# Graph attention on one core: half of the identity products on ScalarE, and small maxima and sums between other VectorE work

**Trace summary.** One profiled execution on the slowest core, in us unless ns is written; L12 is line 12 of the kernel. 1 busy time (PEld: TensorE's weight loads), 2 busy tenths in 40 slices (PEclk: granted clock), 3 DMA queues, 4 the chain that ended last, 5 costly groups with the idle time before them and its releaser, 6 DMA issues. The chain is left out here.

```text
span 31693.4 us, 502595 instructions
## 1 busy us (share of the span) xinstructions
PE 24023.2 (76%) x109314; PEld 18516.8 (58%) x109315; DVE 24254.7 (77%) x32783; ACT 18078.1 (57%) x66055; POOL 18898.2 (60%) x21357
## 2 busy tenths in 40 slices
PE   0000000788666888998979999999999999999999
PEld 0000000444222675444448888888888888888888
DVE  6700001788899765666669999999999999999999
ACT  0000000455333563333339998998998998998998
POOL 0177775577566103777766666665665665665665
PEclk9999999655899877999989999999999999999999
DMA  2011112788211103778779999998999999998998
GB/s 88 8 23 23 23 23 86 235 257 258 38 25 25 19 19 121 260 260 250 260 213 356 356 353 336 356 356 326 356 356 334 356 356 334 356 356 327 356 356 320
DMA packets 2447167, 7224.57 MB, mean 228 GB/s; under 512 B 1370586, under 2 KB 1861242, under 8 KB 2025116
## 3 DMA queue, kind: packets, MB, share of 16 engines
q1 hardware_dynamic: 1642732, 6302.75, 53.8%
q0 software_dynamic: 694720, 730.46, 10.1%
q10 hardware_dynamic: 109680, 190.99, 1.6%
HBM read 6075.15 MB, written 1147.36 MB: 228 GB/s over the span
## 5 line engine op out<-in xcount | busy, mean ns | idle before, releaser
L1680 POOL DMA_INDIRECT e_got<-round_table,e_index x9696 | 9185.7, 947 | 5349.5 <-ACT e_weight L1730 2615.4
L1851 DVE TENSOR_TENSOR e_weight<-e_weight,e_wide 128x2048 f32<-128x2048 f32 x7272 | 9709.9, 1390 | 175.5 <-DMA e_weight<-edge_weights 92.9
L1781 PE MATMUL e_node<-e_weight,e_hot 128*128 128x256 f32 x38784 | 9011.3, 386 | 113.4 <-DVE e_weight L1851 113.3
L1730 ACT ACTIVATE e_weight<-e_weight,e_got 128x32 f32<-128x32 f32 x38784 | 8452.1, 306 | 121.0 <-DMA e_weight<-edge_weights 121.0
L1781 PEld LDWEIGHTS e_node<-e_weight,e_hot 128*128 128x128 f32 x38784 | 7215.1, 191 | 1005.1 <-issue 116.2
L1781 PE MATMUL e_wide<-e_weight,e_hot 128*128 128x256 f32 x19392 | 4580.9, 379 | 0.0
L1781 PEld LDWEIGHTS e_wide<-e_weight,e_hot 128*128 128x128 f32 x19392 | 3684.5, 190 | 501.0
L656 PE MATMUL t_turned<-ident,t_group 128*32 128x128 f32 x49 | 11.7, 417 | 5123.1 <-POOL t_group L647 5123.1
L713 POOL DMA_INDIRECT g_got<-second_table,g_index x3232 | 3067.1, 949 | 932.2 <-issue 740.1
L490 ACT ACTIVATE harm_t<-harm_t 128x101 f32<-128x101 f32 x16 | 6.1, 383 | 5599.9 <-DVE harm_t L519 5353.4
L1507 PE MATMUL g_weight_ps<-w,g_hidden 128*128 128x512 f32 x6464 | 3025.2, 611 | 189.6 <-DVE g_weight L1548 172.8
(11 more groups left out here) (274 smaller groups left out, 32873.3 us busy)
## 6 DMA issues: line engine op xcount, KB each, us to landing
e_weight<-edge_weights SPq DMA_DIRECT2D x2424, 2048.0 KB
edge_weights<-g_weight SPq DMA_DIRECT2D x808, 1024.0 KB
e_got<-round_table,e_index POOLq DMA_INDIRECT x9696
edge_hidden<-h_hidden ACTq DMA_DIRECT2D x404, 256.0 KB, 4.0
g_hidden<-edge_hidden SPq DMA_DIRECT2D x808, 128.0 KB
g_got<-second_table,g_index POOLq DMA_INDIRECT x3232
edges_by_src<-pad ACTq DMA_DIRECT2D x16, 2020.0 KB, 34.9
edges_by_dst<-pad ACTq DMA_DIRECT2D x16, 2020.0 KB, 49.3
```

What stands on the lines that cost most here:

```text
L1680: g_.indirect_dma_start(got[q][:, u, :], None, k.round_table, bass.IndirectOffsetOnAxis(ap=index[q // 2][:, at:at + 1], axis=0)).then_inc( ...
L1730: half = a_.activation(w, w, ACT.Copy, scale=got[q][:, V - 1, f:f + 1])
L1781: last = t_.matmul(into, hot[q][:, u, :], weight[q][:, u, m * FOLD:(m + 1) * FOLD], start=m == 0, stop=m == 3)
L1851: v.tensor_tensor(w, w, x, ALU.mult).then_inc(done, 1)
```

**Timings so far.**

| | before |
|---|---|
| median of 3 executions | 31,703.37 us (31,686.55 to 31,710.04) |
| profiled execution, its own time | 31,695.21 us |
| its span | 31,693.4 us |
| busy in the span: PE / DVE / ACT / POOL | 76% / 77% / 57% / 60% |
| maxima, 8082 to 10,477 us (2395 us), busy us: PE / DVE / ACT / POOL | 1673.3 / 2164.9 / 762.8 / 1568.1, granted clock 0.96 |
| attention, 10,484 to 12,102 us (1618 us), busy us: PE / DVE / ACT / POOL | 1387.4 / 1083.1 / 1031.5 / 0.0, granted clock 0.78 |

**Reference program.**

```python
hp = jnp.einsum('nf,hfo->hno', h, w)
a_src = jnp.einsum('hnf,f->hn', hp, w_src)
a_dst = jnp.einsum('hnf,f->hn', hp, w_dst)
e = a_src[:, src] + a_dst[:, dst] + fc_b[0]
e = jax.nn.leaky_relu(e, negative_slope=0.2)
seg_max = jax.ops.segment_max(e.T, src, num_segments=n)
e = jnp.exp(e - seg_max.T[:, src])
seg_sum = jax.ops.segment_sum(e.T, src, num_segments=n)
att = e / seg_sum.T[:, src]
msg = att[:, :, None] * hp[:, dst, :]
agg = jax.vmap(lambda m: jax.ops.segment_sum(m, src, num_segments=n))(msg)
out = agg.mean(axis=0) + bias
```

**Modification.** In the stage of the maxima the second half of the products with the identity (tiles 2 and 3 of a chunk) is made by ScalarE, as eight copies of the identity with a scale per partition, instead of one VectorE multiply. The semaphore `diag_made` becomes one for each half, and ScalarE marks one chunk ahead of its copies. VectorE's four maxima into `most` no longer stand all behind the second reduction: the first stands between the product and the second reduction. In the attention stage additions into `pooled` and weighings alternate tile by tile, the addition first, where the four weighings stood before the four additions. In both the wait for the previous accumulation now stands ahead of the next one, not behind each.

```diff
--- before.py
+++ after.py
@@ -956,7 +956,8 @@
         copied, passed, started, ident_made = (sem(f"m_{n}") for n in ("copied", "passed", "started", "ident_made"))
         landed, base = k.landed, k.landed_base
         stored = [sem(f"m_stored{q}") for q in range(Q)]
-        near, made, shifted, diag_made, spread_s, taken, kept = (sem(f"m_{n}") for n in ("near", "made", "shifted", "diag_made", "spread", "taken", "kept"))
+        near, made, shifted, spread_s, taken, kept = (sem(f"m_{n}") for n in ("near", "made", "shifted", "spread", "taken", "kept"))
+        diag_made = [sem(f"m_diag_made{h}") for h in range(PAIRS)]
         block = ctx.enter_context(nc.Block())
 
         @block.sync
@@ -979,13 +980,37 @@
         @block.scalar
         def _(act):
             nc.scalar.activation(ident_ps[:, 0:P], k.ident[:, :], ACT.Copy).then_inc(ident_made, 1)
-            with act.Fori(0, k.TURNS) as i:
+
+            def mark(i, q):
+
+                c = i * Q + q
+                act.wait_ge(spread_s, c * PAIRS + PAIRS)
+                one_hot_away(k, s, c, hot[q], near)
+                act.wait_ge(near, c + 1)
+                one_hot_of(k, hot[q]).then_inc(made, 1)
+
+            def spread(i, q):
+
+                c, h = i * Q + q, PAIRS - 1
+                act.wait_ge(shifted, c + (Q + 1))
+                act.wait_ge(spread_s, c * PAIRS + (Q - 1) * PAIRS)
+                for u in range(HALF):
+                    for head in range(HEADS):
+                        last = nc.scalar.activation(diag[q % 2 * PAIRS + h][:, u, head, :], k.ident[:, :], ACT.Copy,
+                                                    scale=moved[:, q % 2, h * HALF + u, head:head + 1])
+                last.then_inc(diag_made[h], 1)
+
+            def turn(i, last=False):
                 for q in range(Q):
-                    c = i * Q + q
-                    act.wait_ge(spread_s, c * PAIRS + PAIRS)
-                    one_hot_away(k, s, c, hot[q], near)
-                    act.wait_ge(near, c + 1)
-                    one_hot_of(k, hot[q]).then_inc(made, 1)
+                    spread(i, q)
+                    if not (last and q == Q - 1):
+                        mark(*((i, q + 1) if q < Q - 1 else (i + 1, 0)))
+
+            act.sem_inc(diag_made[1], 2)
+            mark(0, 0)
+            with act.Fori(0, k.TURNS - 1) as i:
+                turn(i)
+            turn(k.TURNS - 1, last=True)
 
         @block.tensor
         def _(pe):
@@ -995,7 +1020,7 @@
                     c = i * Q + q
                     pe.wait_ge(made, c + 1)
                     for h in range(PAIRS):
-                        pe.wait_ge(diag_made, c * PAIRS + (h + 1))
+                        pe.wait_ge(diag_made[h], c + (h * 2 + 1))
                         pe.wait_ge(taken, c * PAIRS + (h + 1))
                         for u in range(HALF):
                             last = nc.tensor.matmul(spread_ps[h][:, u, :], hot[q][:, h * HALF + u, :],
@@ -1008,14 +1033,15 @@
             wide = [P, HALF * HEADS, P]
 
             def shift(i, q):
+                dve.wait_ge(diag_made[1], i * Q + (q + 1))
                 v.tensor_scalar(moved[:, q % 2, :, :], got[q][:, :, D:F], k.least[:, 0:1], None, ALU.add).then_inc(shifted, 1)
 
-            def spread(i, q, h):
+            def spread(i, q):
                 dve.wait_ge(shifted, i * Q + (Q + q + 1))
-                v.tensor_tensor(diag[q % 2 * PAIRS + h][:, :, :, :].rearrange("p u h e -> p (u h) e"),
+                v.tensor_tensor(diag[q % 2 * PAIRS][:, :, :, :].rearrange("p u h e -> p (u h) e"),
                                 ident_ps[:, 0:P].unsqueeze(1).to_broadcast(wide),
-                                moved[:, q % 2, h * HALF:(h + 1) * HALF, :].rearrange("p u h -> p (u h)").unsqueeze(2).to_broadcast(wide),
-                                ALU.mult).then_inc(diag_made, 1)
+                                moved[:, q % 2, 0:HALF, :].rearrange("p u h -> p (u h)").unsqueeze(2).to_broadcast(wide),
+                                ALU.mult).then_inc(diag_made[0], 1)
 
             def take(i, q, h):
                 c = i * Q + q
@@ -1023,39 +1049,44 @@
                 v.tensor_reduce(best[q % 2][:, h * HALF * HEADS:(h + 1) * HALF * HEADS],
                                 spread_ps[h][:, :, :].rearrange("p u (h e) -> p (u h) e", h=HEADS), AXX, ALU.max).then_inc(taken, 1)
 
-            def keep(i, q):
+            def keep(i, q, at, u):
 
                 c = i * Q + q
-                at = blocks_of(k, dve, s, c)
-                dve.wait_ge(taken, c * PAIRS + 2 * PAIRS)
-                for u in range(U):
-                    to = k.most[:, bass.ds(at[u], 1), :].rearrange("p a h -> p (a h)")
-                    v.tensor_tensor(to, to, best[q % 2][:, u * HEADS:(u + 1) * HEADS], ALU.max).then_inc(kept, 1)
-                    dve.wait_ge(kept, c * U + (u + 1))
+                to = k.most[:, bass.ds(at[u], 1), :].rearrange("p a h -> p (a h)")
+                dve.wait_ge(taken, c * PAIRS + (PAIRS + u // HALF + 1))
+                dve.wait_ge(kept, c * U + (u + 1))
+                v.tensor_tensor(to, to, best[q % 2][:, u * HEADS:(u + 1) * HEADS], ALU.max).then_inc(kept, 1)
+
+            def finish(i, q, between=None):
+
+                at = blocks_of(k, dve, s, i * Q + q)
+                take(i, q, 0)
+                if between:
+                    spread(*between)
+                keep(i, q, at, 0)
+                take(i, q, 1)
+                for u in range(1, U):
+                    keep(i, q, at, u)
 
             def turn(i, first=False):
 
                 for q in range(Q):
-                    before = (i, q - 1) if q >= 1 else (i - 1, Q - 1)
-                    some = q >= 1 or not first
                     dve.wait_ge(landed[q], i * (16 * U) + (base + 16 * U))
                     shift(i, q)
-                    for h in range(PAIRS):
-                        if some:
-                            take(*before, h)
-                        spread(i, q, h)
-                    if some:
-                        keep(*before)
+                    if q >= 1 or not first:
+                        finish(*((i, q - 1) if q >= 1 else (i - 1, Q - 1)), between=(i, q))
+                    else:
+                        spread(i, q)
 
             dve.sem_inc(taken, PAIRS)
             dve.sem_inc(shifted, Q)
+            dve.sem_inc(kept, 1)
             dve.wait_ge(ident_made, 1)
             turn(0, first=True)
             with dve.Fori(1, k.TURNS) as i:
                 turn(i)
-            for h in range(PAIRS):
-                take(k.TURNS - 1, Q - 1, h)
-            keep(k.TURNS - 1, Q - 1)
+            finish(k.TURNS - 1, Q - 1)
+            dve.wait_ge(kept, k.TURNS * Q * U + 1)
     k.landed_base += 1 * k.TURNS * 16 * U
 
 
@@ -1227,52 +1258,57 @@
                 step(v.tensor_scalar(z, z, 0.0, None, ALU.min))
                 dve.sem_inc(scored, 1)
 
-            def weigh(i, q):
+            def weigh(i, q, u):
+
+                dve.wait_ge(powered, i * Q + (q + 3))
+                p, f = load[q], got[q]
+                wide = [P, HEADS, D]
+                return v.tensor_tensor(p[:, u, 0:HEADS * D].rearrange("p (h f) -> p h f", h=HEADS),
+                                       f[:, u, 0:D].unsqueeze(1).to_broadcast(wide),
+                                       p[:, u, HEADS * D:W].unsqueeze(2).to_broadcast(wide), ALU.mult)
+
+            def add(i, q, at, u):
 
                 c = i * Q + q
-                dve.wait_ge(powered, c + 3)
-                p, f = load[q], got[q]
+                dve.wait_ge(reached, c + (Q + 1))
+                dve.wait_ge(summed, c * U + (u + 1))
+                to = k.pooled[:, bass.ds(at[u], 1), :].rearrange("p a w -> p (a w)")
+                v.tensor_tensor(to, to, sums[q % 2][:, u, 0:W], ALU.add).then_inc(summed, 1)
+
+            def finish(added_one=None, weighed_one=None):
+
+                if added_one:
+                    at = blocks_of(k, dve, s, added_one[0] * Q + added_one[1])
                 for u in range(U):
-                    wide = [P, HEADS, D]
-                    last = v.tensor_tensor(p[:, u, 0:HEADS * D].rearrange("p (h f) -> p h f", h=HEADS),
-                                           f[:, u, 0:D].unsqueeze(1).to_broadcast(wide),
-                                           p[:, u, HEADS * D:W].unsqueeze(2).to_broadcast(wide), ALU.mult)
-                last.then_inc(loaded, 1)
-
-            def add(i, q):
-
-                c = i * Q + q
-                step = Steps(dve, summed, c * U)
-                at = blocks_of(k, dve, s, c)
-                dve.wait_ge(reached, c + (Q + 1))
-                for u in range(U):
-                    to = k.pooled[:, bass.ds(at[u], 1), :].rearrange("p a w -> p (a w)")
-                    step(v.tensor_tensor(to, to, sums[q % 2][:, u, 0:W], ALU.add))
-                dve.sem_inc(added, 1)
+                    if added_one:
+                        add(*added_one, at, u)
```

(21 more changed lines are left out.)

**After the run.** The kernel after takes 31,375.9 us (median of 4 executions, 31,363.8 to 31,389.3) against 31,695.2 us of the kernel before beside it: a ratio of 0.99, 95% interval 0.9888 to 0.9913, so 319 us less. The forecast was 515 us less, 31,190 us, and the measured time lies 16 us above the range's upper end.

The account below looks back on a forecast made before the run. VectorE was taken to bound the maxima, then GpSimd; attention was put at 3.5 us a chunk for TensorE. Gains of 335 and 180 us sum to 515 us, so 31,190 us, between 31,070 and 31,360 us.

Parts of the forecast that it names:

- GpSimd's unhindered pace (5.04 us): Maxima: with VectorE at about 4.7 us, GpSimd sets the pace; 5.1 us a chunk taken, about 335 us less.
- ScalarE's copies: Maxima: eight 128x128 copies take 2.6 us, start right after the shift and should stay off the path.
- With its marks ScalarE was put at 4.6 us a chunk: Maxima: ScalarE's copies (2.6 us), marks (1.28) and their second pass (0.63) take an estimated 4.6 us.
- the step that failed: Attention: a chunk falls from about 3.97 us by 0.45 us to 3.5 us, about 180 us less.
- alternating additions and weighings: Attention, VectorE: four weighings (0.90 us) and four additions (1.60 us) should take about 1.95 us when alternating.
- the first addition fills the wait for the exponential: Attention, VectorE: the first addition runs during the wait for the exponential; no separate size given.
- VectorE could do 3.2 us a chunk: Attention: VectorE could reach 3.2 us a chunk; the lower part of the range stands for this.
- TensorE would leave 3.5 us: Attention: TensorE, busy 86% at a granted clock of 0.78, holds chunks at 3.5 us; the range's upper part.
- loads come ready later: Attention: TensorE's loads now come ready later, one reason for taking 3.5 us where VectorE could do 3.2.
- The way to the other side: Attention: clock falls to 0.5, busy 3.43 us become 5.4, about +580 us; kernel near 31,950 us; slower 0.02.

**Why the prediction was wrong in size and right in direction.**

**The main cause of the gain.** The kernel got 319 us faster because one of VectorE's two 1.21 us products per chunk of the maxima went to ScalarE, and the chunk fell from 5.93 to 5.07 us, where GpSimd's gathers set the pace. With this product moved and nothing else changed in the maxima, the stage took 2064 us against 2059 with all of the change and 2402 before. With only the new places of the small maxima, and the block numbers loaded ahead of the first reduction as the change does, it took 2452 us. So the product is the cause, and the places give nothing by themselves. Inside the change they matter all the same, since they make up for the earlier load: with that load and the product moved, but the small maxima behind the second reduction as before, the stage took 2300 us.

**Maxima: right.** The prediction took GpSimd's unhindered pace (5.04 us) from the start of the stage, said 5.1 us, and 335 us for the stage; it was 5.07 us and 343 us. ScalarE's copies were put at 2.6 us and took 2.44, and they stay off the path. (With its marks ScalarE was put at 4.6 us a chunk; the terms given add up to 4.5, and it was busy 4.24.) What the prediction had not seen is how little room VectorE has. A kernel with the product moved, but with the block numbers loaded between shift and first reduction and the small maxima behind, took 5.68 us a chunk, and the one with the load where it was before, behind the second reduction, 5.09 us. With the small maxima behind, it is the place of that load in VectorE's order that decides whether GpSimd's pace is reached. The change itself also loads between shift and first reduction, and reaches 5.07 us with its new places.

**Attention: the step that failed.** The prediction said that alternating additions and weighings take about 1.95 us, that "the first addition fills the wait for the exponential", that VectorE could do 3.2 us a chunk, and that TensorE would leave 3.5 us, a gain of 180 us. The stage became 46 us longer, 4.07 us a chunk. With attention put back alone the stage took 1617 us and the kernel 31,343 us, so it is this part that cost it. The alternation was right: 1.93 us on average at the full clock. The first addition did not fill the wait: it has a wait of its own, 0.92 us at the full clock from the end of the rating, for the loading of four block numbers into VectorE's registers (0.344 us) and the arithmetic around it. Before, this ran while four queued weighings were executing. The prediction costed only instructions that count as busy, and this one doesn't. A kernel that leaves out the load and the arithmetic of the addresses, by adding to four fixed blocks (its sums are then wrong), had full-clock chunks of 3.18 us in place of 3.93, and its stage took 296 us less. That 3.18 us is close to the 3.2 us forecast for VectorE is in part luck: this kernel saves about 0.2 us of address arithmetic in the alternation as well, and its VectorE still waits for TensorE's sums.

**And the second ring.** In the new order the last weighing ends a whole alternation after the first addition starts. TensorE's sums start behind it, and the next chunk's first addition needs them, so each chunk waits for the one before it in a ring. At the lower level of the clock this ring is the longest: sums of 2.13 us, 0.15 us to the first addition and an alternation of 1.93 us are 4.2 us of a chunk of 4.37 us, against chunks of 3.96 us before. With half of the sums left out, chunks at that level took 3.90 us. The prediction said that loads come ready later and gave TensorE 0.3 us for it; it did not follow the ring back to the first addition.

**Together.** In the two traces it is 343 us instead of 335 in the maxima, 46 us lost instead of 180 us won in attention, and 33 us from the spread of all other stages. The term that failed is attention's, by 226 us and in its sign; the whole came out in the forecast direction because the maxima gave seven times what attention cost.

**The way to the other side.** It was a clock falling to its lower level through closer work, at 5.4 us a chunk and 580 us for the stage. The clock did fall a little in attention (0.78 to 0.75), but not for that reason: with closer work (the fixed blocks) it rose to 0.90. The price was wrong too, and the trace before could have told. The prediction scaled all of TensorE's busy time by the clock, but chunks at the lower level took 3.96 us before and 4.37 us after, not 5.4. By the latter the whole stage at the lower level would cost an estimated 160 us over before (4.37 us less 3.97, times 404). Two stretches of the trace before, one at each level:

```profile
11203.00:11216.00 13.00, 9.98 (x72) 8.27 (x71) 8.62 (x39) 9.18 (x26) 0.00 (x0) 1.00 0.07 17
11216.50:11226.50 10.00, 10.00 (x48) 9.91 (x47) 6.71 (x32) 5.74 (x16) 0.00 (x0) 0.50 0.06 15
```

At the lower level TensorE had no idle time left in this stretch (10.00 of 10.00 us), before the change already, and with fixed blocks the chunks there still took 4.00 us. None of the orders of VectorE tried here brought lower-level chunks with all of the sums under 3.95 us; what an order can win, it wins at the full clock and in the share of time spent there.

**What stays open.** How the 0.58 us between rating and first addition divides into load and arithmetic, and whether an order exists that covers both. Two places for the load were tried with the sums right. Ahead of the rating the chunk took 4.10 us, as the gap only moved; under two weighings it took 4.07 us, as these cover only a part and the wait for the exponential came back. Why the change's new places make up for the load's place in the maxima was not tested. Every run but the one with attention put back is a single execution.

**What to carry to other kernels.**

Before instructions are reordered, list what the engine's queue does between them. Here register loads and address arithmetic cost nothing only while queued work without waits was executing, and the profile counts them as busy nowhere. A wait put down to an engine that had finished 0.6 us earlier is the sign of it. Where several engines form a ring, follow the last instruction of the new order to the first one of the next chunk, at both levels of TensorE's clock.

**What the runs showed of the hardware.**

- VectorE's register load of four words took 0.344 us (median of 368), and its engine could execute queued instructions meanwhile: at 11,705.63 us of the trace before, three more weighings ran during and behind it. In attention after, the gap from rating to first addition that holds this load was 0.88 to 0.92 us, and 1.41 us once in four chunks (medians at the full clock). The Trainium skill, Perfetto Trace Analysis, Sequencer Loop, has it that the sequencer pushes engine instructions into a queue and starts control instructions itself. By that rule a load behind a wait is exposed and one behind queued work is not, and the traces agree (0.38 us between shift and reduction where it is exposed, none where it isn't).
- Less TensorE work gave a lower clock in both cases tried, and in one of them a slower stage. In attention with additions to four fixed blocks the granted clock was 0.90 and the stage 1368 us; with half of TensorE's sums left out on top of that it was 0.50 and 1482 us. In the kernel after, leaving out half of the sums took the clock from 0.75 to 0.50, and the stage from 1664 to 1594 us. The Trainium skill, TensorE: Matmul & The Clock Gate, Part 1, says that the throttled state is the default and activity releases it. These runs agree so far as the stages with fewer matmuls (6472 against 8080) were granted the lower clock; by the profile's busy time TensorE was the busier in them (1466 of 1482 us against 1221 of 1369 us).
- Eight 128x128 copies with a scale for each partition took 2.44 us on ScalarE: one starts every 0.29 us, though each is recorded with 0.386 us.
